# Signals that place GpSimd's output operations beside VectorE's transposes, in a fused graph-attention and LSTM kernel

**Profiler page.** How to read it: one execution, slowest core, us unless ns; L and a number is a source line. 1 busy time by engine, 2 the same in 40 slices (tenths; PEclk the granted TensorE clock), 3 DMA queues, 4 the chain that set the end, 5 groups by cost and what they waited for, 6 DMA issues and landing times. The chain is left out here.

```text
span 2887.1 us, 40550 instructions
## 1 busy us (share of the span) xinstructions
PE 2647.2 (92%) x11024; PEld 1993.2 (69%) x11024; DVE 2414.8 (84%) x3395; ACT 2089.0 (72%) x3107; POOL 534.8 (19%) x634
## 2 busy tenths in 40 slices
PE   4669999999999999999899999999999999987993
PEld 3557777777777777777677777777777777764662
DVE  4589999999999999998899999999999999962444
ACT  2488888888888888888688777778777778742331
POOL 3400000000000000000222222222122222223552
PEclk9889999999999999999999999999999999998996
DMA  9135555555556555555465555555655555612334
GB/s 246 42 83 139 138 138 138 138 138 138 138 138 137 136 137 136 134 136 135 99 142 133 140 125 122 123 137 134 140 127 122 122 133 134 140 59 69 120 119 135
DMA packets 107491, 371.10 MB, mean 129 GB/s; under 512 B 24512, under 2 KB 58304, under 8 KB 74560
## 3 DMA queue, kind: packets, MB, share of 16 engines
q1 hardware_dynamic: 91392, 320.35, 48.9%
q0 software_dynamic: 13824, 46.15, 4.1%
q10 hardware_dynamic: 2240, 4.20, 0.5%
HBM read 315.76 MB, written 54.85 MB: 128 GB/s over the span
## 5 line engine op out<-in xcount | busy, mean ns | idle before, releaser
L909 PE MATMUL ps_o<-wh,turnd 128*128 128x257 f32 x8192 | 1857.7, 381 | 37.2 <-DVE turnd L756 26.9
L909 PEld LDWEIGHTS ps_o<-wh,turnd 128*128 128x128 f32 x8192 | 1535.6, 190 | 320.0 <-issue 60.3
L617 ACT ACTIVATE ex<-raw,small 128x512 f32<-128x512 f32 x1024 | 678.1, 710 | 327.0 <-DVE small L742 327.0
L749 DVE TENSOR_TENSOR raw<-ex,raw 128x1024 f32<-128x1024 f32 x512 | 645.7, 1281 | 123.9 <-ACT raw L621 118.2
L621 ACT ACTIVATE raw<-raw,small 128x512 f32<-128x512 f32 x1024 | 676.2, 708 | 0.0
L719 DVE CUSTOM_DVE_ANT_0 raw<-t_sb,raw 128x2048 f32<-128x2048 f32 x256 | 604.1, 2361 | 44.4 <-ACT raw L607 37.7
L756 DVE STREAM_TRANSPOSE turnd<-raw 128x2048 f32<-128x2048 f32 x256 | 589.8, 2304 | 2.5 <-PE ps_o L909 2.5
L607 ACT ACTIVATE raw<-raw,small 128x2048 f32<-128x2048 f32 x256 | 503.7, 1992 | 112.4 <-DMA raw<-adj 96.4
L538 POOL TENSOR_TENSOR small<-small 128x1 f32<-128x1 f32 x64 | 44.2, 691 | 1098.3 <-DVE small L798 1098.3
L931 PE MATMUL ps_g<-wih,xnT 128*128 128x512 f32 x512 | 242.1, 595 | 0.0
L940 PE MATMUL ps_g<-whh,hT 128*128 128x512 f32 x512 | 230.2, 592 | 1.2 <-ACT xp L638 1.2
(11 more groups left out here) (174 smaller groups left out, 1960.8 us busy)
## 6 DMA issues: line engine op xcount, KB each, us to landing
raw<-adj SPq DMA_DIRECT2D x1024, 256.0 KB, 9.5
xp_dram<-xp POOLq DMA_DIRECT2D x64, 512.0 KB, 2.9
raw<-xp_dram SPq DMA_DIRECT2D x32, 512.0 KB, 3.5
wh<-x SPq DMA_DIRECT2D x32, 256.0 KB, 11.2
x_in<-x SPq DMA_DIRECT2D x64, 128.0 KB, 6.8
x_dram<-x POOLq DMA_DIRECT2D x64, 128.0 KB, 2.3
out<-wh SPq DMA_DIRECT2D x8, 1024.0 KB, 7.8
base_dram<-base POOLq DMA_DIRECT2D x32, 128.0 KB, 2.0
```

What stands on the lines that cost most here:

```text
L617: nc.scalar.activation(ex[:, h, g % 2, :], raw[:, u, g, c * W:(c + 1) * W], ACT.Exp, bias=BOUND1[u][:, g:g + 1], scale=1.0)
L749: v.tensor_tensor(both, ex[:, h, :, :], both, ALU.max).then_inc(merged, 1)
L909: last = nc.tensor.matmul(ps_o[u][:, 0:D + 1], turnd[:, c % 2, b * P:(b + 1) * P], wh[:, c * BQ + b, 0:D + 1], start=c == 0 and b == 0, st ...
```

**Starting point.**

| | before |
|---|---|
| time, median of 3 runs | 2886.6 us (2884.33 to 2887.65) |
| profiled execution: its own time, its span | 2888.69 us, 2887.1 us |
| TensorE matmul busy | 2647.2 us (92%) |
| VectorE busy | 2414.8 us (84%) |
| ScalarE busy | 2089.0 us (72%) |
| GpSimd busy | 534.8 us (19%) |
| period of a warm tile (L538 at 1009.27 and 1045.79 us) | 36.52 us |
| period of a main tile (L538 at 2089.91 and 2129.12 us) | 39.21 us |

**Task.**

```python
# layer 0, gnn: h = layernorm(x), [8192, 256]
Wh = h @ W
e = leaky_relu(Wh @ a[:256] + (Wh @ a[256:]).T, 0.2)
attention = softmax(where(adj > 0, e, -9e15), axis=1)
x = x + elu(attention @ Wh)

# ffn: xs = layernorm(x)[None]
lstm_out = lstm(xs, W_ih, W_hh, b_ih, b_hh)              # 8192 steps, H = 256
logits = lstm_out @ W_lin.T + b_lin                      # two classes
w = argmax(logits)[..., None] * lstm_out
inc = cumsum(w)
prefix, suffix = inc - w, inc[:, -1:] - inc
x = x + 2 * lstm_out + prefix * fw_att + suffix * bw_att
```

**Patch.** GpSimd does the same five operations with the same operands, and three of its places wait for one signal more. The multiply by `fb0` waits until VectorE has made the bounds of the next tile, which is directly before the transpose of the last quarter. The two forward additions of a tile move into the next turn, and wait until VectorE has done the seventh step of `divide`, directly before the transpose of the second quarter. The backward multiply and subtraction wait for the guard that stands directly before the transpose of the third quarter. The end of the program is written out for the last two tiles. Apart from that, the transfers of adjacency are issued for partitions 0, 64, 32, 96 in place of 0, 32, 64, 96.

```diff
@@ sync, load @@
                     for g in range(SETS):
-                        for q in range(SETS):
+                        for q in (0, 2, 1, 3):
                             sp.dma_start(raw[q * R:(q + 1) * R, u, g, :],
                                          adj_lq[bass.ds(position, 1), g, q, :, :].rearrange("o i w -> (o i) w")
                                          ).then_inc(adj_loaded[u][g], 16)
@@ gpsimd @@
-                def forward_part(mm, u):
+                def forward_weight(n, mm, u, more):
+
+                    pool.wait_ge(picked, at(mm, 3, 3))
+                    if not (isinstance(mm, int) and mm == 0):
+                        pool.wait_ge(base_ready, at(mm, 1, 1))
+                    if more >= 1:
+                        pool.wait_ge(bound_step, at(n, TOPS, 2 * TOPS))
+                    nc.gpsimd.tensor_tensor(w3[:, :], S2[:, u, :], fb[:, 0, :], ALU.mult).then_inc(part_a, 1)
+
+                def forward_part(mm):
 
                     if not (isinstance(mm, int) and mm == 0):
                         pool.wait_ge(base_stored, at(mm, 16, 0))
-                    pool.wait_ge(picked, at(mm, 3, 3))
-                    nc.gpsimd.tensor_tensor(w3[:, :], S2[:, u, :], fb[:, 0, :], ALU.mult).then_inc(part_a, 1)
                     pool.wait_ge(h_ready, at(mm, 1, WARM + 1))
+                    pool.wait_ge(fin, at(mm, FIN, FIN * (WARM + 1) + 7))
                     nc.gpsimd.tensor_tensor(base[:, :], x1[:, :], h2[:, :], ALU.add).then_inc(x1_added, 1)
                     pool.wait_ge(x1_added, at(mm, 1, 2))
                     hold(pool)
                     pool.wait_ge(part_a, at(mm, 3, 1))
                     nc.gpsimd.tensor_tensor(base[:, :], base[:, :], w3[:, :], ALU.add).then_inc(part_a, 1)
 
-                def backward_part(mm, u):
+                def backward_part(n, mm, u, more):
                     pool.wait_ge(picked, at(mm, 3, 6))
                     pool.wait_ge(part_a, at(mm, 3, 2))
+                    if more >= 1:
+                        pool.wait_ge(guarded, at(n, SETS, SETS + 3))
                     nc.gpsimd.tensor_tensor(w3[:, :], S2[:, 1 - u, :], fb[:, 1, :], ALU.mult).then_inc(part_a, 1)
                     pool.wait_ge(part_a, at(mm, 3, 3))
                     nc.gpsimd.tensor_tensor(base[:, :], base[:, :], w3[:, :], ALU.subtract).then_inc(base_ready, 1)
@@ gpsimd, turn @@
+                        if late:
+                            forward_part(mm - 1)
                         finish_rstd(m)
                         finish_x(m, position)
                         if late:
-                            backward_part(mm - 1, u)
+                            backward_part(n, mm - 1, u, more)
                             store_base(mm - 1, position - 1)
                         finish_in(m, position)
                         if mm is not None:
-                            forward_part(mm, 1 - u)
+                            forward_weight(n, mm, 1 - u, more)
```

More of the change, by code:

```diff
@@ L584, in turn @@
                         if mm is not None:
-                            forward_part(mm, 1 - u)
+                            forward_weight(n, mm, 1 - u, more)
                 for _ in tiles(pool, turn):
                     pass
+                forward_part(L - 2 - WARM)
                 finish_rstd(L - 1)
                 finish_x(L - 1, OFF - 1)
-                backward_part(L - 2 - WARM, 0)
+                backward_part(L, L - 2 - WARM, 0, 0)
                 store_base(L - 2 - WARM, OFF - 2)
                 finish_in(L - 1, OFF - 1)
-                forward_part(L - 1 - WARM, 1)
-                backward_part(L - 1 - WARM, 1)
+                forward_weight(L, L - 1 - WARM, 1, 0)
+                pool.wait_ge(base_stored, 16 * (L - 1 - WARM))
+                pool.wait_ge(h_ready, L)
+                nc.gpsimd.tensor_tensor(base[:, :], x1[:, :], h2[:, :], ALU.add).then_inc(x1_added, 1)
+                pool.wait_ge(x1_added, L - WARM + 1)
+                hold(pool)
+                pool.wait_ge(part_a, 3 * (L - 1 - WARM) + 1)
+                nc.gpsimd.tensor_tensor(base[:, :], base[:, :], w3[:, :], ALU.add).then_inc(part_a, 1)
+                backward_part(L, L - 1 - WARM, 1, 0)
                 store_base(L - 1 - WARM, OFF - 1)
```

**Forecast.** The prediction took VectorE to pace the main tiles at 39.2 us and TensorE to bind afterwards, leaving 37.3 us; about 1.85 us less in 30 tiles gave 55 us, so 2832 us, within 2818 to 2860 us.

**After the run.** The edit saved 1.7% of the run time.

| | before | after |
|---|---|---|
| time, median | 2885.93 us (2884.33 to 2887.65, 4 runs) | 2835.81 us (2835.14 to 2837.51, 4 runs) |
| profiled execution: its own time, its span | 2888.69, 2887.1 us | 2837.51, 2835.8 us |
| period of a warm tile (L538 at 1300.31 and 1336.82 us after) | 36.52 us | 36.51 us |
| period of a main tile (L538 at 1832.96 and 1870.53 us after) | 39.21 us | 37.57 us |

The changed kernel takes 0.9827 of the time, 95% interval 0.981 to 0.9844: 50.1 us less.

A forecast was written before the change was run, and what follows sets the result against it.

The forecast's parts named there:

- about 2 us: In a main tile, VectorE's merges, guards and small spread multiply are slowed by GpSimd by about 2 us per tile.
- The operations cost nothing where they are now: Beside VectorE's transposes: two GpSimd operations with hand-over, about 1.8 us, fit into 2.3 us without loss.
- The forecast fear: GpSimd's add, right before VectorE rewrites x1, holds that write about 1 us a tile, near 2917 us; slower had chance 0.04.
- the milder one: The rstd operation falls behind a guard and delays the normalisation; milder than the held write, no size given.
- TensorE would bind afterwards, near 37.1 us a tile: In main tiles TensorE's own work then binds: 36.5 us as in a warm tile plus about 0.6 us for logits.
- main tile of 37.3 us: Forecast length of a main tile after the change: TensorE's 37.1 us with some waits left.
- 1.85 us a tile: Forecast saving in each of 30 main tiles, off 39.2 us, 55 us in all.
- The transfer order, priced at nothing: The new order of adjacency transfers gains nothing, since ScalarE, which waits for them, has slack: 977.56 us busy of 1160.

**Why the time came out as predicted, and which step was wrong.**

**The cause of the gain.** In the kernel before, GpSimd's five output operations of a tile ran beside VectorE's merges, guards and the small spread multiply, which read two operands from the same memory, and one side or both were held up; beside the transposes, which read one, neither is. VectorE and GpSimd in a main tile before (x2 stands for two merges in one row):

```profile
2093.46 2.89 DVE L749 TENSOR_TENSOR raw<-ex,raw 128x1024 f32<-128x1024 f32 x2
2093.72 1.55 POOL L564 TENSOR_TENSOR w<-S,fb 128x256 f32<-128x256 f32 x1 [2.43 <-DVE S L831]
...
2095.34 1.59 POOL L566 TENSOR_TENSOR base<-base,w 128x256 f32<-128x256 f32 x1
...
2096.27 2.81 DVE L719 CUSTOM_DVE_ANT_0 raw<-t_sb,raw 128x2048 f32<-128x2048 f32 x1
...
2101.25 2.24 DVE L719 CUSTOM_DVE_ANT_0 raw<-t_sb,raw 128x2048 f32<-128x2048 f32 x1
...
2102.21 1.86 POOL L553 TENSOR_TENSOR w<-S,fb 128x256 f32<-128x256 f32 x1
...
2103.54 0.57 DVE L725 TENSOR_TENSOR spread<-spread_of,gm 128x16 f32<-128x16 f32 x1
```

The same three of VectorE's instructions after, with no operation of GpSimd beside them:

```profile
1836.52 2.35 DVE L769 TENSOR_TENSOR raw<-ex,raw 128x1024 f32<-128x1024 f32 x2
...
1838.79 2.28 DVE L739 CUSTOM_DVE_ANT_0 raw<-t_sb,raw 128x2048 f32<-128x2048 f32 x1
...
1845.52 0.17 DVE L745 TENSOR_TENSOR spread<-spread_of,gm 128x16 f32<-128x16 f32 x1
```

Who is held up goes in these rows by who started first. The multiply that started 0.96 us into a guard took 1.86 us in place of 0.73, while the guard took 2.24 us. An addition that started 0.01 us before a merge (the rows from 2118 us further down) kept its 0.73 us, and the merge took 1.80 us in place of 1.23.

Removing these five operations from the kernel before gave 2836.73 us; moving them beside the transposes gave 2835.81 us, from 2885.93 us. Taking the three new waits away again gave 2882.56 us. So the contention is the whole gain. VectorE's busy time per main tile fell by 2.2 us (36.20 to 34.02), close to the "about 2 us" that the prediction had for it; how the tile became 1.65 us shorter by it is shown below.

**The operations cost nothing where they are now: right.** The prediction rested on one pair in the trace of the kernel before, a transpose of 2.31 us with a multiply of 0.74 us inside. In the trace after, the moved operations lie inside transposes in all main tiles but the last few, and all 256 transposes keep their length (the transposes write the tile `turnd`; minimum, median and maximum in ns):

```profile
L776 DVE STREAM_TRANSPOSE turnd<-raw x256: 2269/2303/2315, 162.8 to 2519.8; 128x2048 f32<-128x2048 f32 x128
```

Leaving the operations out of the changed kernel gave 2834.38 us, no resolved difference from 2835.81 us. The Trainium skill, in "SBUF — State Buffer", section "Who interferes with whom", says that a VectorE instruction with at most one input in SBUF (the core's on-chip memory), outside the two-port fast modes, doesn't contend with GpSimd, while one with two such inputs contends with a GpSimd instruction that reads SBUF. This case agrees: 2303 ns for the transposes, with GpSimd beside them or not, but a guard of 2.81 us in place of 2.28 in the kernel before. The forecast fear, that GpSimd's addition would hold VectorE's write of `x1`, did not come true: the addition ended at 1867.19 us, and the write began at 1869.04 us. Nor did the milder one, that the `rstd` operation (the power for the row normalisation, L538) would come late: it starts 0.08 us after VectorE's step before it, in both kernels.

**TensorE would bind afterwards, near 37.1 us a tile: wrong.** The prediction read that from TensorE's busy share, 98.6% in the warm tiles, and took the whole 36.5 us of a warm tile for TensorE's own work. With one product in 16 left out of each tile (8 of 128 recorded matmuls, 1.57 us less of TensorE's busy time in a main tile) the changed kernel took 2833.3 us, no resolved difference from 2835.81, and the kernel before 2883.3 us. A busy share near one was no proof that TensorE set the pace: its matmuls overlap, their recorded ends are modelled, and with a shorter mask the same products fitted into 36.74 us in a main tile and 35.79 us in a warm one. The Trainium skill, in "Perfetto Trace Analysis", section "Identifying the Most-Contended Engine", calls the matmul busy share not a good measure of how close a kernel is to the roofline, and names the busy share of the weight loads as one to use instead. Here these are busy for 28.23 of 37.57 us, 75%, which agrees that TensorE had room. How little room it was came from the run with the shorter mask: there a warm tile shortened once products were left out, with the weight loads busy for 28.03 of 35.79 us, 78%.

**What decides the size: a chain of VectorE and ScalarE.** Each tile has the same cycle. VectorE finishes the bounds (the offsets that the exponentials add to their inputs); from there ScalarE works through exponentials, gate values and a mask without a recorded wait, and VectorE's first guard waits for that mask; from the guard VectorE is the one that has work all the time, up to the next bounds, with no wait over 0.16 us. The timeline after, VectorE and ScalarE:

```profile
1848.64 0.15 DVE L762 SCALAR_TENSOR_TENSOR small<-small 128x4 f32<-128x4 f32 x1
...
1848.99 1.33 ACT L637 ACTIVATE ex<-raw,small 128x512 f32<-128x512 f32 x2 [5.00 <-DVE small L762]
...
1860.02 1.99 ACT L627 ACTIVATE raw<-raw,small 128x2048 f32<-128x2048 f32 x1
1860.15 1.23 DVE L769 TENSOR_TENSOR raw<-ex,raw 128x1024 f32<-128x1024 f32 x1
...
1862.20 2.29 DVE L739 CUSTOM_DVE_ANT_0 raw<-t_sb,raw 128x2048 f32<-128x2048 f32 x1 [0.82 <-ACT raw L627]
...
1863.40 2.00 ACT L627 ACTIVATE raw<-raw,small 128x2048 f32<-128x2048 f32 x1 [1.14 <-DMA raw<-adj]
```

And before:

```profile
2107.04 0.15 DVE L742 SCALAR_TENSOR_TENSOR small<-small 128x4 f32<-128x4 f32 x1
...
2118.42 1.99 ACT L607 ACTIVATE raw<-raw,small 128x2048 f32<-128x2048 f32 x1
2118.53 0.73 POOL L555 TENSOR_TENSOR base<-x,h 128x256 f32<-128x256 f32 x1 [14.46 <-DVE h L821]
2118.54 1.80 DVE L749 TENSOR_TENSOR raw<-ex,raw 128x1024 f32<-128x1024 f32 x1
...
2120.59 2.48 DVE L719 CUSTOM_DVE_ANT_0 raw<-t_sb,raw 128x2048 f32<-128x2048 f32 x1 [0.25 <-ACT raw L607]
```

From the end of the bounds to the guard it is 13.41 us after and 13.40 us before: ScalarE's part of the cycle, the same in both. VectorE's part is the rest of the period, 24.16 us in place of 25.81, so 1.65 us came off it. That is what the contention in this part adds up to: 0.54 us on two merges (2.89 to 2.35), 0.53 on a guard (2.81 to 2.28), 0.40 on the spread multiply (0.57 to 0.17) and 0.19 on the first guard (2.48 to 2.29), 1.66 us together. The last merge's 0.57 us (1.80 to 1.23) lay in ScalarE's part, and turned into a longer wait of the guard for the mask (0.25 to 0.82 us). The 1.65 us a tile times some 30 tiles are 49 us; 50 were measured. Halving that one mask of ScalarE in the changed kernel took the wait away and 48 us off the time (2787.99 us), which a cut of TensorE's work could not do.

**The number was close for a partly wrong reason.** The prediction's main tile of 37.3 us was measured at 37.57, and its 1.85 us a tile at 1.65. That the forecast came so near is in part luck: the main tile did not fall to 37.0 us because 0.57 us of the contention lay in ScalarE's part of the cycle, and not because of TensorE. Whoever had used the prediction's model for a next step would have worked on TensorE and gained nothing.

**The transfer order, priced at nothing: right, but not for the reason given.** Putting the old order back alone gave 2838.67 us, no resolved difference, and ScalarE's wait for adjacency in the main tiles rose from 26.3 to 39.7 us over 28 tiles. The prediction's reason was that ScalarE has slack (977.56 us busy of 1160). On the mean it has, but not in its own part of the cycle, as the halved mask shows. The order costs nothing because the wait for adjacency lies in VectorE's part: in the rows after, above, it ends at 1863.40 us, behind the start of the first guard at 1862.20 us.

**What to carry to other kernels.**

When GpSimd shares a stretch with a busy VectorE, look which VectorE instructions grow beside it and which don't, and use a signal to start GpSimd's work at the ones that don't; the move cost nothing here, where the results are only stored. To know what a saving will be worth, follow the cycle from engine to engine over one period and ask in which part the saved time lies; a saving in a part where another engine ends last becomes a wait. Before an engine with a busy share near one is called the limit, take some work from it and see whether the period falls.

**What was unexpected of the hardware.**

TensorE's records show 98.6% busy in the warm tiles at a period of 36.5 us, and the same products ran at a period of 35.79 us once the mask was shorter; the granted clock was 1.00, the full 2.4 GHz, in both stretches. Of VectorE and GpSimd, the one that started second was held up, in the rows above. Issuing the four 32-partition transfers of a group for partitions 0, 64, 32, 96 brought the median from issue to landing from 9.4 us (the changed kernel with the old order) to 8.8 us; why was not tested.
